# The x1 scratch with 264 rows a channel, the lifted operand loaded as four transfers of 24 partitions behind the row images

## What was changed

The scratch has 264 rows a channel instead of 256, so that the 24 rows (channel, block) that one quarter of the operand needs lie at one stride. In a quarter of the partitions the order is now channel, then block (3 x channel + block), and no longer block, then channel; the tables of the lift weights are loaded with that permutation, and the mean and the variance of each partition's group come from a third product with a third layout of the averaging matrix. The twelve operand transfers of 8 partitions, five of them between the two halves of the row images, become four of 24 partitions behind the second half. The eight spare rows of each channel are cleared once. Not shown below are enlargements of small tiles (`power`, `gm`, `mv`, `gnps`), new names for slices of `mv` and the new semaphore `s_pad`. fc1, fc2 and their seven banks are as before.

```diff
@@ -110,8 +110,9 @@
+
...
-    to = np.stack([g, np.arange(128) // 32])
+    to = np.stack([g, np.arange(128) // 32, np.arange(128) % 32 // (NBLK * SC)])
...
@@ -138,7 +139,7 @@
-        x1_d = nc.dram_tensor("x1_d", [C, H, W], F32, kind="Internal")
+        x1_d = nc.dram_tensor("x1_d", [C, NBLK * KROWS, W], F32, kind="Internal")
...
@@ -218,7 +220,8 @@
         OPERANDS = 16 * (2 * NQ + 2)
-        LIFTED = 16 * (BLOCKS + 4)
+        LIFTED = 16 * (4 + 4)
+        X1_CH = NBLK * KROWS * W
...
@@ -235,7 +238,8 @@
-                  (liftt, lift_t[:, 0:32]), (liftb, lift_b), (lg, lift_g), (gridm, gridf), (mixb, mix_b),
+                  (liftt[:, CH - 16:32], lift_t[:, CH - 16:32]),
+                  *[(liftt[:, k:CH - 16:NBLK], lift_t[:, C * k:C * k + C]) for k in range(NBLK)], (liftb, lift_b), (lg, lift_g), (gridm, gridf), (mixb, mix_b),
...
@@ -278,14 +282,14 @@
 
         block = ctx.enter_context(nc.Block())
 
-        def combed(dram, start, rows):
-
-            return bass.AP(dram, start, [[W, rows], [PIX, C], [1, W]])
+        def combed(dram, start, rows, channel=PIX):
+
+            return bass.AP(dram, start, [[W, rows], [channel, C], [1, W]])
 
         @block.sync
         def _(sp_):
             for dst, src in consts:
-                sp_.dma_start(dst, src).then_inc(s_w, 16)
+                sp_.dma_start(dst, src, allow_slow_non_contiguous=True).then_inc(s_w, 16)
             sp_.dma_start(wspec[:, :], spec_w[0, :, :]).then_inc(s_wsp, 16)
             sp_.wait_ge(s_set, 1)
             for r, par, dy, dx in conv_taps:
@@ -334,30 +338,24 @@
                 sp_.wait_ge(s_fo, i * PU + HEAD_FO)
                 for c in range(4):
                     sp_.dma_start(lifted[32 * c + 24:32 * c + 28, :], grid[4 * c:4 * c + 4, :]).then_inc(s_lift, 16)
-                def lift_rows(blocks):
-                    for c, k in blocks:
-                        p, n = 32 * c + C * k, kept(c, k, 0, PU)
-                        sp_.dma_start(lifted[p:p + C, 0:n * W], bass.AP(x1_d, (KROWS * k + YY * c) * W, [[PIX, C], [1, n * W]])
-                                      ).then_inc(s_lift, 16)
-
                 def first_images(t):
                     for n in range(SC):
-                        sp_.dma_start(himg0[n][64 * t:64 * t + 64], bass.AP(x1_d, n * PIX + t * (PIX // 2),
-                                                                            [[ROW2, 64], [SC * PIX, G], [1, ROW2]])
+                        sp_.dma_start(himg0[n][64 * t:64 * t + 64], bass.AP(x1_d, n * X1_CH + t * (PIX // 2),
+                                                                            [[ROW2, 64], [SC * X1_CH, G], [1, ROW2]])
                                       ).then_inc(s_himg[n], 16)
 
-                upper = [(c, k) for k in range(NBLK) for c in range(4) if KROWS * k + YY * c + YY <= H // 2]
                 for u in range(UNITS):
                     sp_.wait_ge(s_x1, i * UNITS + (u + 1 + HEAD_X1))
                     for t in (2 * u, 2 * u + 1):
-                        sp_.dma_start(combed(x1_d, NQ * t * W, NQ), xt[:, t * W:t * W + W]).then_inc(s_x1st[t // UNITS], 16)
+                        sp_.dma_start(combed(x1_d, NQ * t * W, NQ, X1_CH), xt[:, t * W:t * W + W]).then_inc(s_x1st[t // UNITS], 16)
                     if u == 4:
                         sp_.wait_ge(s_x1st[0], i * (16 * UNITS) + 16 * UNITS)
                         first_images(0)
-                        lift_rows(upper)
                 sp_.wait_ge(s_x1st[1], i * (16 * UNITS) + 16 * UNITS)
                 first_images(1)
-                lift_rows([(c, k) for k in range(NBLK) for c in range(4) if (c, k) not in upper])
+                for c in range(4):
+                    sp_.dma_start(lifted[32 * c:32 * c + NBLK * C, :], bass.AP(x1_d, YY * c * W, [[KROWS * W, NBLK * C], [1, PART]])
+                                  ).then_inc(s_lift, 16)
                 sp_.wait_ge(s_out, i * OUT + HEAD_OUT)
                 sp_.sem_inc(s_pace, 1)
                 for l in range(1, LAYERS):
@@ -389,8 +387,8 @@
-                def rows_of(dram, start, c, k, a, n):
-                    return bass.AP(dram, start + (KROWS * k + YY * c + 2 * a) * W, [[PIX, C], [1, n * W]])
+                def rows_of(dram, start, channel, c, k, a, n):
+                    return bass.AP(dram, start + (KROWS * k + YY * c + 2 * a) * W, [[channel, C], [1, n * W]])
...
@@ -398,7 +396,7 @@
-                                sp_.dma_start(xo[q % 2][p:p + C, 0:n * W], rows_of(x1_d, 0, c, k, a, n)).then_inc(s_xr[q % 2], 16)
+                                sp_.dma_start(xo[q % 2][p:p + C, 0:n * W], rows_of(x1_d, 0, X1_CH, c, k, a, n)).then_inc(s_xr[q % 2], 16)
...
@@ -407,7 +405,7 @@
-                                sp_.dma_start(rows_of(out, i * (C * PIX), c, k, a, n), xo[q % 2][p:p + C, 0:n * W]
+                                sp_.dma_start(rows_of(out, i * (C * PIX), PIX, c, k, a, n), xo[q % 2][p:p + C, 0:n * W]
...
@@ -426,8 +424,10 @@
             sp_.wait_ge(s_set, SETUP_V)
+            sp_.dma_start(bass.AP(x1_d, PIX, [[X1_CH, C], [1, X1_CH - PIX]]), lifted[0:C, 0:X1_CH - PIX]).then_inc(s_pad, 16)
...
                 load(0, n)
+            sp_.wait_ge(s_pad, 16)
...
@@ -448,7 +448,7 @@
-                for layout in range(2):
+                for layout in range(3):
                     mm = nc.tensor.matmul(gnps[:, 2 * layout + r:2 * layout + r + 1], gm[:, layout, :], mv[:, 3 * r:3 * r + 1],
...
@@ -845,13 +845,12 @@
-                    V.tensor_scalar(spectral_var, gnps[:, 3:4], EPS, None, ALU.add)
-                V.tensor_scalar(mv[:, 6:7], gnps[:, 1:2], EPS, None, ALU.add)
+                    V.tensor_scalar(lift_mean, gnps[:, 4:5], inside[:, 1:2], None, ALU.mult)
+                V.tensor_scalar(variances, gnps[:, 1:6:2], EPS, None, ALU.add)
...
-                    V.tensor_scalar(lift_mean, mean, inside[:, 1:2], None, ALU.mult)
-                    V.tensor_scalar(lift_rstd, rstd, inside[:, 1:2], inside[:, 2:3], ALU.mult, ALU.add)
+                    V.tensor_scalar(lift_rstd, row_rstd, inside[:, 1:2], inside[:, 2:3], ALU.mult, ALU.add)
...
@@ -957,7 +956,7 @@
-                nc.gpsimd.tensor_tensor(mv[:, 8:10], mv[:, 6:8], power[:, :], ALU.pow).then_inc(s_rstd, 1)
+                nc.gpsimd.tensor_tensor(rstds, variances, power[:, :], ALU.pow).then_inc(s_rstd, 1)
...
```

More of the change, by code:

```diff
@@ L178, in program @@
         mix13 = sb("mix13", [128, 2, 32]); mix2 = sb("mix2", [128, G, 32])
-        power = sb("power", [128, 2])
+        power = sb("power", [128, 3])
         beta = sb("beta", [128, 12]); sp = sb("sp", [128, 12]); spt = sb("spt", [128, 12]); rsp = sb("rsp", [128, 12])
@@ L184, in program @@
         invr = sb("invr", [128, 2, NBLK * 4 * YY]); invc = sb("invc", [128, W])
-        gm = sb("gm", [128, 2, 128]); inside = sb("inside", [128, 3]); flat = sb("flat", [128, 4 * KY])
-        stats = sb("stats", [128, CHUNKS, 6]); mv = sb("mv", [128, 13])
+        gm = sb("gm", [128, 3, 128]); inside = sb("inside", [128, 3]); flat = sb("flat", [128, 4 * KY])
+        stats = sb("stats", [128, CHUNKS, 6]); mv = sb("mv", [128, 15])
         ot = sb("ot", [128, 2, 12, 32])
         PS = ctx.enter_context(nc.psum_tensor("PS", [128, 8, 512], F32))
-        gnps = PS[:, 3, 0:4]
-        mean, spectral_var, rstd, spectral_rstd = mv[:, 2:3], mv[:, 7:8], mv[:, 8:9], mv[:, 9:10]
-        spectral_shift, lift_mean, lift_rstd = mv[:, 10:11], mv[:, 11:12], mv[:, 12:13]
+        gnps = PS[:, 3, 0:6]
+        mean, variances, rstds = mv[:, 2:3], mv[:, 6:9], mv[:, 9:12]
+        rstd, spectral_rstd, row_rstd = mv[:, 9:10], mv[:, 10:11], mv[:, 11:12]
+        spectral_shift, lift_mean, lift_rstd = mv[:, 12:13], mv[:, 13:14], mv[:, 14:15]
         s_w = sem("weights_loaded"); s_set = sem("setup_vector"); s_sact = sem("setup_scalar")
@@ L210, in program @@
         s_fc1 = sem("fc1_done"); s_silu = sem("silu_done"); s_fc2 = sem("fc2_done")
-        s_pace = sem("store_admitted"); s_xr = [sem(f"residual{n}_loaded") for n in range(2)]; s_fo = sem("result_ready"); s_out = sem("result_stored")
+        s_pace = sem("store_admitted"); s_pad = sem("rows_below_cleared"); s_xr = [sem(f"residual{n}_loaded") for n in range(2)]; s_fo = sem("result_ready"); s_out = sem("result_stored")
         HEAD_MM2, HEAD_X1, HEAD_OUT, HEAD_FO = 2, 2, 1, 2
```

## What the kernel has to compute

```python
def reference(x, ...):                     # x: (32, 8, 256, 256) f32
    def _gn(v, G=4, eps=1e-5):             # mean and variance over each pair of channels of an image
        ...
    # layer 0: masked 3x3 convolution 8 -> 32, relu, 1x1 back to 8
    x = x + _L0_conv_ref(_gn(x), W1, b1, W2, b2)
    # layer 1, four groups of two channels
    h = concatenate([_gn(x) by group, gridx, gridy])
    h = gconv1x1(h, fc0_w, fc0_b)          # lift: 4 inputs to 10 channels a group
    for i in range(4):
        h = spectral_conv(h, sp_w1[i], sp_w2[i]) + gconv1x1(h, w_w[i], w_b[i])   # 24 x 12 modes are kept
        if i < 3:
            h = gswish(h, betas[i])
    h = gswish(gconv1x1(h, fc1_w, fc1_b), betas[3])       # 10 -> 128 a group
    return x + gconv1x1(h, fc2_w, fc2_b)
```

## The kernel as it stood

| | us |
|---|---|
| median of 3 runs | 23119.48 |
| lowest, highest | 23109.37, 23122.18 |
| the profiled execution's own time | 23173.32 |
| its span in the trace | 23171.0 |
| TensorE matmul busy | 17836.7 (77%) |
| ScalarE busy | 13087.0 (56%) |
| VectorE busy | 4541.0 (20%) |
| chain that ended last | PE 58%, DMA 27%, DVE 7% |
| in that chain: from the x1 scratch (hmem<-x_d), to it (x_d<-arena) | 4%, 2% |
| mean granted TensorE clock | 0.873 |

### Profiler output for the unedited kernel

The page is one execution under the profiler, slowest core; times in us unless marked ns, Lnnn a source line. Parts: engine busy times, 40 slices in busy tenths (PEclk is TensorE's granted clock), DMA queues, the critical chain, the costliest instruction groups (busy, mean ns, idle before and its releaser), DMA issues.

```text
span 23171.0 us, 590215 instructions
## 1 busy us (share of the span) xinstructions
PE 17836.7 (77%) x252434; PEld 7858.2 (34%) x252434; DVE 4541.0 (20%) x8917; ACT 13087.0 (56%) x16068; POOL 45.0 (0%) x69
## 2 busy tenths in 40 slices
PE   4788777887777877788777787778787778877778
PEld 2333333333333333333333333333333333333333
DVE  2111221112211122111221111211112211122111
ACT  2666456664466644666545665456664566644666
POOL 0000000000000000000000000000000000000000
PEclk8888888888888988889888898888888888888889
DMA  4334443334433344333444334443344433344333
GB/s 149 92 93 137 142 146 102 94 125 146 144 110 97 114 145 143 112 108 104 143 143 122 99 108 139 143 141 91 99 137 142 146 98 94 129 146 144 109 95 117
DMA packets 1497568, 2829.48 MB, mean 122 GB/s; under 512 B 126469, under 2 KB 395741, under 8 KB 1466985
## 3 DMA queue, kind: packets, MB, share of 16 engines
q1 hardware_dynamic: 1492353, 2789.18, 39.4%
q10 hardware_dynamic: 2408, 0.28, 0.0%
HBM read 1547.46 MB, written 1241.52 MB: 120 GB/s over the span
## 4 chain that ended last, share of the span: by engine, by line
PE 58%; DMA 27%; DVE 7%; issue 4%; SPq 2%; ACT 1%; ACTq 0%; DVEq 0%
PE PS L602 20%; PE PS L616 18%; DMA h_d<-hmem 17%; DMA arena<-h_d 5%; DVE gst L907 4%; PE PS L501 4%; PE PS L568 4%; DMA hmem<-x_d 4%; PE PS L472 3%; PE PS L512 3%; PE PS L563 3%; PE PS L522 2%; DMA x_d<-arena 2%; PE PS L481 1%; PE PS L536 1%
## 5 line engine op out<-in xcount | busy, mean ns | idle before, releaser
L708 ACT ACTIVATE arena<-PS 128x512 f32<-128x512 f32 (+1 forms) x8448 | 8186.0, 1021 | 718.4 <-PE PS L602 191.8
L602 PE MATMUL PS<-hmem,f1w 31*128 31x512 f32 x33792 | 4831.6, 641 | 103.8 <-DVE hmem L944 42.1
L616 PE MATMUL PS<-arena,f2w 128*32 128x512 f32 x33792 | 4512.3, 606 | 37.6 <-ACT arena L708 35.9
L568 PE MATMUL PS<-invc,gst 24*32 24x256 f32 x90112 | 3086.8, 422 | 227.7 <-issue 224.3
L701 ACT ACTIVATE hmem<-PS 128x2048 f32<-128x2048 f32 x1056 | 1982.8, 1878 | 1622.6 <-PE PS L568 1622.6
L501 PE MATMUL PS<-arena,fwdr 128*32 128x256 f32 x15360 | 1243.0, 450 | 1985.3 <-DMA arena<-h_d 1984.5
L669 ACT ACTIVATE arena<-PS 128x256 f32<-128x256 f32 x1024 | 392.4, 383 | 3951.8 <-PE PS L501 3951.8
L602 PEld LDWEIGHTS PS<-hmem,f1w 31*128 31x128 f32 x33792 | 1322.3, 183 | 3594.6 <-ACT arena L708 3479.3
L568 PEld LDWEIGHTS PS<-invc,gst 24*32 24x32 f32 x90112 | 2124.1, 144 | 1134.0 <-issue 903.5
L563 PE MATMUL PS<-hmem,mix 30*32 30x512 f32 x33792 | 1825.2, 658 | 440.8 <-DVE gst L907 345.1
L680 ACT ACTIVATE gst<-PS 24x264 f32<-24x264 f32 x2560 | 972.8, 380 | 1441.2 <-PE PS L536 1382.1
(11 more groups left out here) (105 smaller groups left out, 7597.3 us busy)
## 6 DMA issues: line engine op xcount, KB each, us to landing
arena<-h_d SPq DMA_DIRECT2D x960, 1024.0 KB, 6.8
h_d<-hmem SPq DMA_DIRECT2D x1408, 512.0 KB, 3.7
h_d<-hmem SPq DMA_DIRECT2D x1408, 256.0 KB, 4.0
shifted<-in_x SPq DMA_DIRECT2D x990, 128.0 KB
wspec<-in_spec_w SPq DMA_DIRECT2D x97, 1200.0 KB, 5.2
arena<-in_x SPq DMA_DIRECT2D x528, 128.0 KB, 2.5
x_d<-arena SPq DMA_DIRECT2D x512, 128.0 KB, 4.3
hmem<-x_d SPq DMA_DIRECT2D x128, 512.0 KB, 6.5
```

The lines of the kernel that those rows point to most:

```text
L568: mm = nc.tensor.matmul(PS[32 * s:32 * s + 32, at + r, y * W:y * W + W], gst[32 * r:32 * r + MODES, s, :, 2 * u + y], invc[32 * r:32 * r + ...
L602: mm = nc.tensor.matmul(PS[:, fc_bank(p, r), :], f1w[32 * r:32 * r + 31, k, g, :], hmem[32 * r:32 * r + 31, g * PART + u * ROW2:g * PART + ...
L616: mm = nc.tensor.matmul(PS[32 * c:32 * c + 32, 7, :], f2w[:, k, g, :], act[p % 2][:, c * ROW2:c * ROW2 + ROW2], start=kg == 0, stop=kg == ...
L708: nc.scalar.activation(act[p % 2][:, strips], PS[:, bank:bank + (3 if rest else 1), :].rearrange("p a b -> p (a b)"), ACT.Silu).then_inc(s ...
```

## Forecast, written ahead of the run

The handoff, with the operand arriving last, was taken to bound the end: 958.2 + 8.1 + 23.5 = 989.8 against 996.8, 7.0 us an image, 224 in 32. Leaning lower for possible per-transfer cost, it predicted 22,860 us, range 22,670 to 22,960.

## Measured

Change in run time: -2.4%.

The changed kernel takes 22,565.03 us (median of 4 runs, 22,560.98 to 22,571.08) where the kernel before takes 23,120.83 us beside it: a ratio of 0.976, 95% interval 0.9748 to 0.9772.

What follows compares the result with a forecast made beforehand.

Steps and rivals of the forecast that it cites:

- What bounds the stretch: Between conv stage and first pixel pass TensorE has only the handoff queued; the operand arrives last, VectorE starting it 9.63 us late.
- The early transfers in front of the stores: Five early operand transfers leave the queue before the last x1 stores; row images issued at about 958.2, ten us earlier.
- The images: Handoff, image issue to normalisation: 28.7 us less 20.5 for seven operand transfers leaves 8.1 us for the row images.
- How the 24 rows are shared: Operand load: 24 rows over at most 16 engines, so some engine has two per transfer, eight in all against seven.
- The price of a row: Operand load: 2.93 us for each 22.5 KB row, 23.5 us for eight rows behind the images.
- its sum of 224: Handoff: operand ready at 989.8 against 996.8, 7.0 us an image, 224 us in 32 images.
- The strongest way to slower: Operand load: eight engines, three rows each, 35.2 us, 4.7 us an image lost, 23,270 us; slower in all 0.08.

## Looking back

### Why the prediction had the direction right and the size wrong

The forecast was faster, 22,860 us with a range of 22,670 to 22,960; the kernel took 22,565. The main cause of the measured gain is that the 22.5 KB rows of the lifted operand no longer go to 8 adjacent partitions at a time: with the rows spread and the order and number of the transfers as before (twelve transfers of 8 partitions three apart, five of them early; the scratch had 264 rows, which alone changed nothing), the kernel took 22,617 us, 0.9757 of the time before, the same as the whole change's 0.976.

- What bounds the stretch. It said that TensorE has nothing else queued in the handoff from the x1 stores to the first pixel pass, and that the lifted operand is the last to arrive, so that every microsecond there is one of the end, 32 times over. That held in the changed kernel (VectorE still waits 3.3 us an image for the operand): for the change and six variants of it the change in store wait and handoff of an image (from the issue of the second half of the row images to the normalisation), times 32, gives the timed difference within 10 us where little moves and within 77 us where much does.
- The early transfers in front of the stores. It said that without them the images are issued ten microseconds earlier. In the second image they were issued 11.9 us earlier (13.7 us after the last stores were issued, then 1.8), 1.9 us more than the term. The forecast let the last stores land in 4.3 us, the median of all the stores of the kernel before; the last three of an image took about 14 us to land there and about 2.4 in the changed kernel, where the median of all is 2.6.
- The images. They were given 8.1 us. Of the 21.4 us of the handoff 5.7 passed from the issue of the images to the start of the first operand row (928.32 to 934.02) and 1.3 from the end of the last row to the normalisation (948.45 to 949.75), 7.0 in all and 1.1 less than the term.
- How the 24 rows are shared. It said two rows of each transfer for the busiest engine, eight in all behind the images against seven before. The trace shows twelve packets at a time and eight rounds. The Trainium skill, DMA: Bandwidth & Descriptors, Why a DMA increments its semaphore by 16 and not by 1, has the number of engines as the largest up to 16 that divides the slowest dimension on both sides. By that rule twelve serve 24 rows at one stride, and the trace agrees; eight serve 8 channels by 3 blocks, and with the scratch put back at 256 rows alone (transfers still of 24 partitions) the packets went eight at a time and the kernel took 22,817 us.
- The price of a row. This is the step that failed: the forecast carried 2.93 us a row over from the transfers of 8 partitions to those of 24, 23.5 us for eight rows. They took 14.4 (934.02 to 948.45), in packets of 1.75 us. The forecast took the price for one of the engine and the size of the packet; the only other thing that it allowed for was that part of it is paid per transfer. It is a price of where the packets go: with its transfers cut into eights of adjacent partitions the changed kernel took 23,366 us and moved the operand at 54 GB/s, cut into eights of partitions three apart 22,762 us and 113 GB/s.
- The account. The row price missed 9.1 us an image, the stores 1.9, the images 1.1: 12.1 in all, 387 us in 32 images, and the row price alone is 291 of them. The forecast was only 295 us too high, as it had allowed 36 us more than its sum of 224, and as the timed gain is 55 us less than 32 times the 19.1 us of the second image.
- The strongest way to slower. It was three rows of each transfer for an engine, on only eight engines at the old price, 23,270 us. The kernel with the scratch back at 256 rows has that sharing, but its rows are spread over the 24 partitions: a round took 1.43 us until the spectral weights were loaded beside it, and the kernel 22,817 us.

What ties the price to partitions is told by the Trainium skill, SBUF — State Buffer, Door 1: The DMA port swizzle: four neighbouring partitions share one DMA port of about 27.2 GB/s, and partitions 0 to 31 share their ports with 32 to 63, while 64 to 127 have others. By the page 8 adjacent partitions reach two ports, and eight rows of 22,528 bytes need 3.31 us, an estimate from its figure; the trace of the kernel before agrees, with many packets of exactly 3.31 us. Its 61 GB/s over 11 us are above the 54 that two ports give by the same figure (an estimate too), so for part of the time more than two must have been in use. By the page 24 partitions reach six ports, an estimate of 163 GB/s; the changed kernel moved 155. The packets' times also alternate with the quarters of the partitions. In the kernel cut into adjacent eights, whose transfers go to quarters 0, 1, 2, 3 in turn, the rows for quarters 1 and 3 took 3.31 us and those for quarter 2 and the next quarter 0 2.76 and 2.77 (medians over the 32 images, from the second transfer to the fifth); the kernel before has 3.31 and 2.76 in the same turns, and the changed kernel 1.75 us, but 1.47 in the first round of quarter 2. By the page quarter 1 queues at the ports that quarter 0 is still using, and quarter 2 does not. Which row belongs to which quarter is taken from the order of issue. That the ports are what limits remains the page's account, which these figures fit; the runs vary the partitions and do not show the ports themselves.

Two things were worth less than they looked. Moving the five early transfers of the operand behind the images, alone, lost 92 us (23,260 us): the 11.7 us an image that the stores gained were paid back by 14.5 us more of handoff. The wider scratch alone was 0.9996 of before, no difference; it pays only through the shape of the wide transfer.

### What to carry to other kernels

When a load's rows are long and few, look at which partitions one transfer writes before counting transfers, bytes or engines: eight rows at a time into adjacent partitions moved 54 to 61 GB/s, and eight at a time into partitions three apart 113. A price read off a transfer's rows holds for a transfer of the same shape; where a change alters the shape (partitions, rows an engine), give the price a range of its own. And a transfer that is slow for such a reason also holds up stores behind it that others wait for; cure the rate first, then the place matters little (558 us gained with the five early, 556 with all behind).

### What the runs showed of the hardware that was not expected

The same 22.5 KB packet took 1.43 us with eight at a time into spread partitions, 1.75 us with twelve at a time into 24 partitions, and about 3.2 us with eight at a time into 8 adjacent ones.

With a shorter handoff TensorE's granted clock rose sooner: in the kernel before it was at 0.5 (1.2 GHz) from 955 to 981 us with TensorE idle for 15.6 us of it and at work again from 973.25, and in the changed kernel it was at 0.5 from 928 us, with TensorE at work again from 933.38 after 3.5 us idle, and back at full speed (2.4 GHz) from 938 us, 2.6 us after the first image's product was copied. The work from that copy to the mixed modes took 10.3 us instead of 12.0 (945.64 less 935.38 against 987.28 less 975.25). The changed kernel gets nothing for it, since the operand lands later still; where the spread transfers stood at the old places, the operand was there first, and the modes, 12.0 us again from the copy (946.18 to 958.20), are what VectorE's normalisation stands behind:

```profile
958.20 0.38 SPq L369 DMA_DIRECT2D wspec<-in_spec_w  x1
...
958.35 3.21 DVE L935 TENSOR_SCALAR hmem<-hmem,mv 128x5632 f32<-128x5632 f32 x1 [0.20 <-issue]
```
